# A two-layer graph network on one core: the pipelined loops of three dense stages written out

**Profile.** How to read it: one execution, slowest core, us unless ns; L and a number is a source line. 1 busy time by engine, 2 the same in 40 slices (tenths; PEclk the granted TensorE clock), 3 DMA queues, 4 the chain that set the end, 5 groups by cost and what they waited for, 6 DMA issues and landing times. The chain is left out here.

```text
span 2167.7 us, 42804 instructions
## 1 busy us (share of the span) xinstructions
PE 1917.6 (88%) x17527; PEld 1685.9 (78%) x17527; DVE 1201.5 (55%) x2258; ACT 923.8 (43%) x1916; POOL 1204.5 (56%) x1007
## 2 busy tenths in 40 slices
PE   0149999999999999997999999995979999999997
PEld 0138888888888888686898989893668999999964
DVE  6789999999999996562334343435520010101058
ACT  6559999999999997551000000001310000000043
POOL 3257887788778661201766666661007666666610
PEclk9999999999999999988999999997999999999998
DMA  4334545444545544008677777750086777777502
GB/s 124 89 131 188 197 192 195 193 192 193 199 192 195 196 192 183 1 0 360 248 297 283 292 283 293 296 215 3 0 344 236 305 300 294 306 297 289 198 14 46
DMA packets 70772, 436.26 MB, mean 201 GB/s; under 512 B 32195, under 2 KB 36280, under 8 KB 55480
## 3 DMA queue, kind: packets, MB, share of 16 engines
q1 hardware_dynamic: 35992, 387.08, 45.4%
q0 software_dynamic: 31568, 36.89, 6.5%
q10 hardware_dynamic: 3024, 9.64, 1.1%
HBM read 292.25 MB, written 141.28 MB: 200 GB/s over the span
## 5 line engine op out<-in xcount | busy, mean ns | idle before, releaser
L903 POOL DMA_INDIRECT rows<-table_dram,row_idx x924 | 1136.3, 1230 | 601.8 <-issue 236.0
L1304 PE MATMUL ps_sum<-region,HL 128*128 128x256 fp8e4 x7840 | 903.2, 274 | 5.0 <-DVE HL L789 5.0
L1304 PEld LDWEIGHTS ps_sum<-region,HL 128*128 128x128 f16 x7840 | 766.4, 99 | 94.9 <-DVE HL L789 5.2
L1156 ACT ACTIVATE region<-ps_cnt 128x392 uint16<-128x392 f32 x1280 | 615.6, 515 | 67.3 <-PE ps_cnt L1194 55.4
L1173 PE MATMUL ps_out<-region,HL 128*128 128x256 fp8e4 x3920 | 641.5, 273 | 1.4 <-ACT sums_t L1110 1.4
L1194 PE MATMUL ps_cnt<-hot_k,hot_l 128*128 128x196 bf16 x2560 | 574.1, 250 | 51.8 <-DVE hot_k L1056 51.1
L1173 PEld LDWEIGHTS ps_out<-region,HL 128*128 128x128 f16 x3920 | 364.3, 98 | 30.3 <-issue 1.9
L1331 ACT ACTIVATE sums_t<-ps_sum 128x256 f32<-128x256 f32 x80 | 30.7, 383 | 790.9 <-PE ps_sum L1304 746.6
L911 DVE TENSOR_TENSOR hot_g<-rel,iota_k 128x512 f16<-128x512 f16 x231 | 97.2, 423 | 448.2 <-PE ps_g L941 447.0
L1194 PEld LDWEIGHTS ps_cnt<-hot_k,hot_l 128*128 128x128 bf16 x2560 | 252.9, 99 | 81.7 <-ACT region L1156 50.7
L1056 DVE TENSOR_TENSOR hot_k<-hot_b,weight 128x1600 bf16<-128x1600 bf16 x320 | 301.5, 982 | 0.0
(11 more groups left out here) (191 smaller groups left out, 1288.8 us busy)
## 6 DMA issues: line engine op xcount, KB each, us to landing
region<-counts_dram SPq DMA_DIRECT2D x78, 3136.0 KB, 10.7
counts_dram<-region SPq DMA_DIRECT2D x40, 3136.0 KB, 10.7
rows<-table_dram,row_idx POOLq DMA_INDIRECT x924
table_dram<-HL ACTq DMA_DIRECT2D x21, 448.0 KB, 15.2
out_dram<-X SPq DMA_DIRECT2D x13, 224.0 KB
region<-row_first_in SPq DMA_DIRECT2D x1, 832.0 KB, 4.4
region<-edge_rows_in,row_of POOLq DMA_INDIRECT x25, 3.7
region<-edge_rows_in SPq DMA_DIRECT2D x1, 309.0 KB
```

The source lines that it names most:

```text
L903: nc.gpsimd.indirect_dma_start(out=rows[:, TB * k + i, :], out_offset=None, in_=self.table, in_offset=bass.IndirectOffsetOnAxis(ap=row_idx ...
L1156: nc.scalar.activation(duo_out(buffer(j), d), duo_in(d), ACT.Copy).then_inc(evicted, 1)
L1304: mm = nc.tensor.matmul(ps_sum[:, t % 2, 0:DP], HL[:, h, :], counts8[t % 3][:, h, :], start=h == 0, stop=h == NB - 1)
```

**Timings so far.**

| what | value |
|---|---|
| median of three runs | 2167.35 us (2162.83 to 2170.91) |
| profiled execution, its own time | 2169.61 us |
| its span in the trace | 2167.7 us, mean granted TensorE clock 0.971 |
| PE busy | 1917.6 us (88%) |
| DVE busy | 1201.5 us (55%) |
| ACT busy | 923.8 us (43%) |
| POOL busy | 1204.5 us (56%) |
| where the dense stages lie | about 870 to 985, 1497 to 1576 and 2066 to 2168 us of the span |

**Task.**

```python
def gcn(h, W, b):
    m = (h @ W)[src] * norm[:, None]
    return jax.ops.segment_sum(m, dst, num_segments=N) + b
h_nuc = jax.nn.elu(gcn(X[:, :32], W_nuc, b_nuc))
h_surf = jax.nn.elu(gcn(X[:, 32:], W_surf, b_surf))
h_fused = jnp.concatenate([h_nuc, h_surf], axis=1)
return jax.nn.softmax(gcn(h_fused, W_fuse, b_fuse), axis=1)
...
y = _mlp3(node_features[source], WM1, bM1, WM2, bM2, WM3, bM3)
z = jax.ops.segment_sum(y, destination, num_segments=node_features.shape[0])
return _mlp3(jnp.concatenate([node_features, z], axis=-1), WU1, bU1, WU2, bU2, WU3, bU3)
...
x = _layernorm(x + layer(x, ...), axis=-1)    # once for each of the two layers
```

**Change tried.**

`stagger` issues every step of a dense stage as its own instructions, with constant unit numbers, addresses and semaphore targets, and no loop. The waits that were grouped for registers (`wait_apart`) become plain waits on constants. The stores of the last stage are written out too. The order of operations on each engine is the same.

```diff
--- before.py
+++ after.py
@@ -100,25 +100,14 @@
         self.eng.wait_ge(self.sem, self.base + self.n)
 
 
-def stagger(eng, stages, count):
+def stagger(stages, count):
 
 
     depth = max(k for k, _ in stages)
-    early = (depth + 3) // 2 * 2
-
-    def step(s, odd, low, high):
+    for s in range(count + depth):
         for k, body in stages:
-            if low <= k <= high:
-                body(s - k, (odd - k) % 2)
-
-
-    for s in range(early):
-        step(s, s % 2, 0, s)
-    with eng.Fori(early // 2, count // 2) as i:
-        for odd in range(2):
-            step(2 * i + odd, odd, 0, depth)
-    for s in range(count, count + depth):
-        step(s, s % 2, s - count + 1, depth)
+            if 0 <= s - k < count:
+                body(s - k, (s - k) % 2)
 
 
 def wait_apart(eng, *waits):
@@ -1530,7 +1519,7 @@
                                                     over(dinv[:, bass.ds(UB * u, UB)]),
                                                     ALU.mult).then_inc(scaled, 1)
 
-                        stagger(pool, [(0, scale)], UNITS)
+                        stagger([(0, scale)], UNITS)
 
                     @block.vector
                     def _(dve):
@@ -1565,13 +1554,14 @@
                                 Hf[:, bass.ds(UB * u, UB), :].rearrange("p j f -> p (j f)"), AX, ALU.max,
                                 apply_absolute_value=True)
 
-                        stagger(dve, [(3, elu), (4, leave), (2, negative)], UNITS)
+                        stagger([(3, elu), (4, leave), (2, negative)], UNITS)
 
                     @block.tensor
                     def _(pe):
                         def turn(u, c):
 
-                            wait_apart(pe, (scaled, u + 1), *([(copied, u - 1)] if not isinstance(u, int) or u > 1 else []))
+                            pe.wait_ge(scaled, u + 1)
+                            wait_past(pe, copied, u - 1)
                             for k in range(EVEN):
                                 mm = nc.tensor.transpose(
                                     ps_t[:, c, P * k:P * k + P],
@@ -1597,7 +1587,7 @@
                             mm.then_inc(fused, 1)
 
                         pe.wait_ge(padded, 2)
-                        stagger(pe, [(4, fuse), (0, turn), (1, hide)], UNITS)
+                        stagger([(4, fuse), (0, turn), (1, hide)], UNITS)
 
                     @block.scalar
                     def _(act):
@@ -1619,7 +1609,7 @@
                                 act.wait_ge(neg_made, 2 * u + m + 1)
                                 nc.scalar.activation(neg[c][:, m, :], neg[c][:, m, :], ACT.Exp).then_inc(exp_made, 1)
 
-                        stagger(act, [(1, copy), (3, exp), (2, linear)], UNITS)
+                        stagger([(1, copy), (3, exp), (2, linear)], UNITS)
 
         def mlp(tag, width, w1, w2, w3, hb, b3, last):
 
@@ -1678,14 +1668,16 @@
                             pool.wait_ge(taken, u + 1)
                             nc.gpsimd.tensor_copy(unit(X, u), into[c][:, 0:UB, :]).then_inc(kept, 1)
 
-                        stagger(pool, [(0, take if last else keep)], UNITS)
+                        stagger([(0, take if last else keep)], UNITS)
 
                     @block.tensor
                     def _(pe):
                         def turn(u, c):
 
-                            wait_apart(pe, (taken, u + 1), *([(taken_x, u + 1)] if last else []),
-                                       *([(copied, u)] if not isinstance(u, int) or u else []))
+                            pe.wait_ge(taken, u + 1)
+                            if last:
+                                pe.wait_ge(taken_x, u + 1)
+                            wait_past(pe, copied, u)
                             for k in range(UB if last else EVEN):
                                 what = into[c][:, k, :] if last else \
                                     into[c][:, 2 * k:2 * k + 2, :].rearrange("p j f -> p (j f)")
@@ -1712,7 +1704,7 @@
 
                         if not last:
                             pe.wait_ge(padded, 2)
-                        stagger(pe, [(4, third), (0, turn), (2, second), (1, first)], UNITS)
+                        stagger([(4, third), (0, turn), (2, second), (1, first)], UNITS)
 
                     @block.scalar
                     def _(act):
@@ -1742,7 +1734,7 @@
                         if not last:
                             act.wait_ge(var_made, 1)
                             nc.scalar.activation(stat[:, 2, :], stat[:, 0, :], ACT.Sqrt).then_inc(std_made, 1)
-                        stagger(act, [(0, take_x), (1, copy), (2, relu), (6, root), (5, square)] if last else
+                        stagger([(0, take_x), (1, copy), (2, relu), (6, root), (5, square)] if last else
                                 [(1, copy), (2, relu)], UNITS)
 
                     @block.vector
@@ -1794,7 +1786,7 @@
                                                     ALU.mult).then_inc(finished, 1)
 
                         if last:
-                            stagger(dve, [(3, relu), (6, normed), (4, leave), (5, variance)], UNITS)
+                            stagger([(3, relu), (6, normed), (4, leave), (5, variance)], UNITS)
                         else:
                             chain = Chain(dve, step_l)
 
@@ -1804,7 +1796,7 @@
                                                     ALU.add).then_inc(var_made, 1)
                             dve.wait_ge(std_made, 1)
                             chain.link(nc.vector.reciprocal(stat[:, 1, :], stat[:, 2, :]))
-                            stagger(dve, [(0, norm), (3, relu), (4, leave)], UNITS)
+                            stagger([(0, norm), (3, relu), (4, leave)], UNITS)
 
                     if last:
                         full = out[0:(NB - 1) * P, :].rearrange("(j p) f -> p j f", p=P)
@@ -1812,12 +1804,11 @@
                         @block.sync
                         def _(sp):
                             def store(u, blocks):
-                                wait_apart(sp, (finished, u + 1))
+                                sp.wait_ge(finished, u + 1)
                                 sp.dma_start(full[:, bass.ds(UB * u, blocks), :],
                                              X[:, bass.ds(UB * u, blocks), :]).then_inc(stored, 16)
 
-                            store(0, UB)
-                            with sp.Fori(1, UNITS - 1) as u:
+                            for u in range(UNITS - 1):
                                 store(u, UB)
                             store(UNITS - 1, UB - 1)
                             sp.dma_start(out[(NB - 1) * P:NODES, :], X[0:LAST, NB - 1, :]).then_inc(stored, 16)
```

**After the run.** Change in run time: -0.24%.

| kernel | median | runs | ratio to before, 95% interval |
|---|---|---|---|
| before | 2167.49 us (2162.83 to 2170.91) | 9 | |
| after | 2161.92 us (2158.01 to 2166.31) | 9 | 0.9976 (0.9965 to 0.9986) |

The medians differ by 5.6 us; the interval, times 2167.5, allows 3.0 to 7.6 us. The two profiled executions have spans of 2167.7 and 2164.5 us, 3.2 us apart.

What follows compares the result with a forecast made beforehand. The prediction took TensorE to bound the two earlier dense stages and VectorE the last; 2167.35 us less 2.9 us from the last stage's six looped steps gave 2164.4 us, with a range of 2158 to 2170 us.

Steps and rivals of the forecast that it cites:

- The two earlier stages give nothing: First two dense stages: TensorE bounds them, loop overhead hides behind products, steps stay at 6.5 and 5.0 us; nothing counted.
- The last stage is bound by VectorE, and its looped steps of 5.78 us fall to TensorE's 5.29 us: Last dense stage: written out, VectorE's six looped steps lose their gaps, down to the 5.29 us TensorE needs per step.
- 2.9 us saved: Last dense stage: six looped steps go from 34.68 to 31.74 us, and all of the saving reaches the kernel's end.
- Late fetching of the longer code: All three stages: straight code fetched late, TensorE stands about 4 us in each, 12 us added, giving 2176.5 us.

**Why the prediction was right, and where its sum was short.**

**Main cause.** The gain is VectorE's loop in the last dense stage. In the traces its six looped steps fell from 34.68 to 31.72 us. With only VectorE's part of that stage written out the steps took 31.70 us and the kernel was 4.1 us faster (interval of the ratio 2.8 to 7.2). With everything written out except that part they took 34.62 us, and the kernel could not be told from the kernel before (0.5 us less by the medians, interval of the ratio from 3.9 less to 0.4 more).

**"The two earlier stages give nothing": right.** TensorE bounds them, and has no gap in their loops: over the eight steps of its loop it was busy 52.20 of 52.20 and 39.65 of 39.65 us, and the straight form took 52.19 and 39.68 us. Written out alone, they did not shorten (77.2 and 61.0 us from first to last transposition, against 77.1 and 60.8). Their register work and jumps hid behind products. About 0.2 us that lies outside the traced span does go with them (see the medians below).

**"The last stage is bound by VectorE, and its looped steps of 5.78 us fall to TensorE's 5.29 us": right.** They came out at 5.29 us, with TensorE busy 31.72 of 31.72 us. VectorE's own limit was near by: steps already written out took 5.27 us. The floor set by TensorE therefore cost almost nothing, but it is a floor now. That more speed on VectorE would not shorten these steps follows from TensorE being busy throughout; no run tried it.

**"2.9 us saved": right in its parts, 0.2 us short in the trace.** The forecast counted only the six steps in the loop. The step ahead of them also carried the way into the loop: 2101.03 to 2106.53, 5.50 us, and after the change 2101.10 to 2106.39, 5.29 us. So 2.96 + 0.21 = 3.2 us; VectorE entered that step 0.07 us later than before and took 0.02 us more behind the six steps, which leaves 3.1 us at the last operation (2164.05 against 2160.97).

**What the gaps were made of.** The trace before shows 0.17 and 0.15 us ahead of two operations of a step whose block of `X` is addressed by a register, against 0.02 us with constants: 6 x 0.28 = 1.7 us. A third, on the block that the second has just taken, has 0.02 us in the loop too. A jump back takes 0.49 us from the step's last operation to the next step instead of 0.08; two of them make 0.8 us. The rest of the 2.96 us, about 0.5 us, is smaller things: register work for waits, the way out of the loop, and two operations that ran longer in the loop (0.71 and 0.88 us instead of 0.63). The lengths of the looped steps give a coarser split. The first, without a jump at its end, took 5.62 us and the second, with one, 5.92; with everything but VectorE's part written out the same two took 5.63 and 5.92. Against 5.29 us that is 0.33 us a step without the jump, by estimate 2.0 us for six steps, and 0.3 us for each of two jumps. No run separated these parts: the one meant to, with the six steps in one iteration of a loop, had constants in the built kernel. That the gaps come from order is read from the trace and the code: the sequencer's address instruction stands behind the wait for the operation ahead of it, and only then does its work. The Trainium skill, page "Perfetto Trace Analysis", section "Per-engine timelines", has the sequencer of VectorE push an engine instruction into a wait queue and go on, while an instruction of the sequencer itself waits in the sequencer; the trace agrees, with 0.09 us of sequencer work that starts only when the operation before it ends.

**The measured medians are larger than 3.1 us.** The full change came out 5.6 us and, once more, 4.4 us faster, the last stage alone 3.1 us, its VectorE part alone 4.1 us. All four intervals hold 3.1 (the first begins at 3.0), and each profiled one has 31.7 us for the six steps. The median after, 2161.9 us, was 2.5 us below the forecast 2164.4 and inside its range of 2158 to 2170 us. About 0.2 us lies outside the trace: the device time is longer than the span by 1.81 to 1.83 us on average in the four sets of runs with the first two stages written out, and by 2.00 to 2.11 us in the four that keep the loops there, the kernel before in both sessions among them. What takes this time isn't shown. Whether a real 1 to 2 us stand behind the rest, which no profiled execution shows as a shorter stage, stays open; the kernel with only the first two stages written out (1.4 us less) and the one with all but VectorE's last part (0.5 us less by the medians, 1.7 by the ratio) allow it and do not show it. Executions of one and the same kernel differ by more: the full change was profiled twice, with spans of 2164.5 and 2159.8 us, and that difference lies in the first dense stage, where the product behind it started at 979.49 us in the one and at 974.83 us in the other. About 1.0 us of it was there at the third group of transpositions (879.22 and 878.18 us), and 3.6 us came in the tail of the stage, where TensorE's granted clock differed (below).

**Late fetching of the longer code, the stated way to a slower time (12 us more, TensorE idle for 4 us in each stage): did not happen.** The instruction queue moved 2.31 MB instead of 2.23 MB, and over the steps that had been loops TensorE was busy all of the time in all three stages, with no stretch longer than before by more than 0.03 us. The 4 us came from no measured row.

**What to carry to other kernels.**

A loop's overhead is worth only what it costs on the engine that bounds the stage: compare looped and written-out steps of that engine in the trace, and take the second engine's step as the floor. On VectorE in a chain of dependent operations, a register address set behind a wait made a gap of 0.15 to 0.17 us here instead of 0.02; a further operation on the same block had no such gap. Here writing out the one loop of VectorE gave the traced gain; no stage became shorter by writing out the 12 others.

**What the runs showed of the hardware.**

At the end of the first dense stage TensorE waits 0.81 us for VectorE, ahead of the 28 products of the last unit but one. What clock it then gets differs between executions. The kernel before and one execution of the full change ran both last groups of products at the lower level. TensorE's timeline, kernel before:

```profile
963.40 6.20 PE L1595 MATMUL ps_f<-w_fuse,region 128*128 128x64 f32 x28 [0.81 <-DVE Hf L1558]
970.42 6.21 PE L1595 MATMUL ps_f<-w_fuse,region 128*128 128x64 f32 x28 [0.81 <-DVE Hf L1558]
979.37 0.37 PE L755 MATMUL ps_max<-ident,top 128*1 128x128 f32 x1 [2.75 <-DVE top L775]
```

and windows of it, with the granted clock in the third column from the right:

```profile
956.30:962.50 6.20, 6.20 (x38) 4.67 (x37) 4.41 (x6) 3.58 (x4) 0.00 (x0) 1.00 0.02 4
963.40:969.60 6.20, 6.20 (x28) 6.02 (x28) 3.67 (x5) 1.79 (x2) 0.00 (x0) 0.50 0.00 0
```

The second profile of the full change, the same two views:

```profile
962.51 3.31 PE L1585 MATMUL ps_f<-w_fuse,region 128*128 128x64 f32 x28 [0.81 <-DVE Hf L1547]
967.35 4.76 PE L1585 MATMUL ps_f<-w_fuse,region 128*128 128x64 f32 x28 [1.52 <-DVE Hf L1547]
974.83 0.37 PE L744 MATMUL ps_max<-ident,top 128*1 128x128 f32 x1 [2.72 <-DVE top L764]
```

```profile
955.40:961.60 6.20, 6.20 (x38) 4.68 (x37) 4.41 (x6) 3.58 (x4) 0.00 (x0) 1.00 0.01 3
...
962.50:965.50 3.00, 2.98 (x27) 3.00 (x28) 2.52 (x4) 1.79 (x2) 0.00 (x0) 1.00 0.00 0
```

The same 28 products took 6.20 us at a granted clock of 0.50 (1.2 GHz) and 3.31 us at 1.00 (2.4 GHz), in both cases behind 6.20 us in which TensorE was busy all of the time and the same 0.81 us of idleness. The product behind the stage started at 974.83 instead of 979.37 us; 0.9 us of that was there when the 28 products began, 3.6 us came here. The kernel with only the last stage written out had the fast form as well (3.31 and 4.81 us), the three other changed kernels of its session the slow one, and the one with VectorE's six steps in one iteration lay between (3.87 and 6.21 us). The full change had both forms, so it does not follow from the change. The time of the start goes with it: the 28 products began 962.3 to 962.5 us into the span in the three faster executions and at 963.4 to 964.2 us in the five slow ones. Why, these runs do not show. The Trainium skill, page "TensorE: Matmul & The Clock Gate", Part 1, gives an idle level of 1.2 GHz and a busy level of 2.4 GHz; the trace agrees, with 0.50 and 1.00 in these windows. A scatter of 3.6 us from one place is larger than the 3.1 us that the trace shows for this change, which is why the stretches of the trace decided more here than the medians did.
